# Four-layer graph network on one core: order of the joint pass, one product for layer three, earlier sums

**Profiler page.** One profiled execution on the slowest core, in us unless ns is written; L12 is line 12 of the kernel. 1 busy time (PEld: TensorE's weight loads), 2 busy tenths in 40 slices (PEclk: granted clock), 3 DMA queues, 4 the chain that ended last, 5 costly groups with the idle time before them and its releaser, 6 DMA issues.

```text
span 2553.2 us, 36090 instructions
## 1 busy us (share of the span) xinstructions
PE 1934.2 (76%) x10529; PEld 1483.8 (58%) x10529; DVE 1535.7 (60%) x2999; ACT 1027.5 (40%) x2103; POOL 1621.2 (63%) x1639
## 2 busy tenths in 40 slices
PE   2888887887887777766556788875787777887885
PEld 1556555655655566655545666664565566666664
DVE  4345454554554699987767888874655555434433
ACT  0444444444444455643333565652333333222221
POOL 5777777777777566667777477745777200776323
PEclk9999999999999899988888999997777666555555
DMA  4343333333333244444444333321111111121110
GB/s 106 62 65 69 69 69 69 69 69 69 69 69 69 71 114 128 116 111 110 109 108 113 83 77 76 78 64 32 37 40 25 36 29 37 37 57 42 35 44 20
DMA packets 240473, 175.57 MB, mean 69 GB/s; under 512 B 104547, under 2 KB 201430, under 8 KB 240342
## 3 DMA queue, kind: packets, MB, share of 16 engines
q1 hardware_dynamic: 189226, 143.14, 22.2%
q0 software_dynamic: 51200, 31.92, 7.6%
HBM read 117.40 MB, written 62.26 MB: 70 GB/s over the span
## 4 chain that ended last, share of the span: by engine, by line
POOL 32%; PE 24%; DVE 20%; issue 18%; ACT 3%; DMA 2%; DVEq 1%; SPq 0%; POOLq 0%; ACTq 0%
PE bank L791 15%; POOL e_rows L680 15%; POOL slot_table L684 8%; POOL src_spread L680 8%; DVE d_x L1100 6%; PE bank L782 5%; DVE d_var L1094 4%; PE bank L884 2%; DVE d_u L1109 2%; ACT d_sq L926 2%; DVE d_inv L1097 1%; DVE e_hidS L1094 1%; DVE e_new L1100 1%; DVE e_var L1094 1%; PE bank L860 1%
## 5 line engine op out<-in xcount | busy, mean ns | idle before, releaser
L680 POOL DMA_INDIRECT e_rows<-in_x_dram,index_all x400 | 395.8, 990 | 145.0 <-issue 121.3
L684 POOL DMA_INDIRECT out_dram<-node_all,index_all x200 | 199.9, 999 | 345.4 <-DMA out_dram<-d_x 170.6
L926 ACT ACTIVATE d_sq<-d_u 125x512 f32<-125x512 f32 x400 | 245.2, 630 | 267.6 <-DVE d_u L1124 134.8
L1094 DVE TENSOR_REDUCE d_var<-d_sq 125x8 f32<-125x512 f32 x400 | 262.7, 677 | 37.9 <-ACT d_sq L926 36.5
L1100 DVE TENSOR_TENSOR d_x<-d_u,d_inv 125x512 f32<-125x512 f32 x400 | 277.1, 693 | 13.7
L1109 DVE TENSOR_TENSOR d_u<-bank,bias 125x512 f32<-125x512 f32 x300 | 201.2, 686 | 117.6 <-PE bank L791 113.4
L938 ACT ACTIVATE d_rowsT<-bank 128x500 f32<-128x500 f32 x300 | 164.9, 583 | 256.6 <-PE bank L782 256.6
L680 POOL DMA_INDIRECT node_all<-edge_rows,source_all x200 | 202.9, 1015 | 96.6 <-issue 63.7
L680 POOL DMA_INDIRECT slot_wide<-slot_table,index_all x200 | 193.8, 969 | 109.9 <-issue 57.3
L680 POOL DMA_INDIRECT src_spread<-spread_table,source_all x200 | 196.4, 982 | 105.0 <-issue 61.9
L684 POOL DMA_INDIRECT slot_table<-edge_all,index_all x200 | 216.1, 1081 | 60.9 <-issue 60.9
(11 more groups left out here) (212 smaller groups left out, 4511.2 us busy)
## 6 DMA issues: line engine op xcount, KB each, us to landing
e_mask<-same_row SPq DMA_DIRECT2D x100, 250.0 KB, 4.4
d_rows<-in_x_dram SPq DMA_DIRECT2D x100, 224.0 KB
out_dram<-d_x SPq DMA_DIRECT2D x100, 224.0 KB
e_mask<-forget_row SPq DMA_DIRECT2D x50, 250.0 KB, 3.4
edge_rows<-e_hidS SPq DMA_DIRECT2D x50, 227.5 KB
edge_rows<-e_new SPq DMA_DIRECT2D x50, 224.0 KB
e_rows<-edge_rows SPq DMA_DIRECT2D x50, 224.0 KB
e_rows<-in_x_dram,index_all POOLq DMA_INDIRECT x400
```

The costliest lines, as they stand in the source:

```text
L680: pool.indirect_dma_start(out=o, out_offset=None, in_=table, in_offset=bass.IndirectOffsetOnAxis(ap=idx_col, axis=0)).then_inc(s, 16)
L684: pool.indirect_dma_start(out=table, out_offset=bass.IndirectOffsetOnAxis(ap=idx_col, axis=0), in_=i, in_offset=None, bounds_check=N - 1, ...
L926: act.activation(o_sq, u, ACT.Square).then_inc(squared, 1)
L1094: dve.tensor_reduce(o_var, i_sq, AX.X, ALU.add).then_inc(summed, 1)
```

**Starting point.**

| | before |
|---|---|
| median of 3 runs | 2538.86 us (2534.81 to 2548.05) |
| the profiled execution's own time | 2554.87 us |
| its span | 2553.2 us |
| busy: TensorE (PE) | 1934.2 us, 76% |
| busy: VectorE (DVE) | 1535.7 us, 60% |
| busy: ScalarE (ACT) | 1027.5 us, 40% |
| busy: GpSimd (POOL) | 1621.2 us, 63% |

**Reference program.**

```python
x = _layernorm(x + _L0_gnn_ref(x, src, dst, edge_attr, ...))   # message MLP, segment sum, update MLP
x = _layernorm(x + _L1_gnn_ref(x, src, dst, W, b))             # segment sum of feat[src], then W
x = _layernorm(x + _L2_gnn_ref(x, src, dst, gamma, beta))      # norm by the spread of node and neighbours
x = _layernorm(x + _L3_gnn_ref(x, edge_index, ...))            # relu(edge linear), segment max, + x @ W_res + b_res
return x
# x: (100000, 64) f32; src, dst: (25000,) i32, sorted by dst; _L3 in short:
msg = relu(concatenate([x_i, x_j - x_i]) @ W_edge + b_edge)
agg = where(isfinite(segment_max(msg, dst)), ..., 0.0)
return agg + x @ W_res + b_res
```

**Modification.** Five things are altered. In layer 2 VectorE scales the rows of step t + 1 right after the norm of step t (`scale`), and no longer at the start of its own step. In layer 3 the scan and the sum behind it come in the first turn in place of the second, and the bias three turns after them. The relu of layer 3 is written by ScalarE into the lower half of the row tile, under the 64 rows that the product with `w_l3` reads, so that one product per tile with a stacked weight (`w_last`) takes the place of two. The spread is worked at lone block 27 in place of 29, and SyncE stores its table there. SyncE in the one-block steps of layer 1 (called layer two in counting from one) loads both chunks before it stores.

```diff
--- before.py
+++ after.py
@@ -46,6 +46,7 @@
     N_PLAIN = 12
     TWICE = 10
     ALONE = 30
+    SPREAD_AT = 27
     D1 = D + 1
     LOW = -3.0e38
     assert BLOCKS == 4 * STEPS and NT == 2 * HALF and D2 == 128 and HID == 128
@@ -87,6 +88,7 @@
         w_l2_dense = sb("w_l2_dense", [128, 128])
         w_l3 = sb("w_l3", [128, 128])
         w_pair = sb("w_pair", [128, 128])
+        w_last = sb("w_last", [128, D])
         w_xj = sb("w_xj", [128, D])
         w_raw = sb("w_raw", [128, 4, D])
         row_mean = sb("row_mean", [128, 8])
@@ -381,16 +383,19 @@
             with eng.Fori(TWICE, STEPS - 1) as t:
                 step1(t, 1)
             step1(STEPS - 1, 1)
-            with eng.Fori(0, ALONE - 1) as t:
+            with eng.Fori(0, SPREAD_AT) as t:
                 dense_step("alone", base[2] + t)
-            dense_step("alone", base[2] + ALONE - 1, [spread()])
+            dense_step("alone", base[2] + SPREAD_AT, [spread()])
+            with eng.Fori(SPREAD_AT + 1, ALONE) as t:
+                dense_step("alone", base[2] + t)
             step3(0, last=False)
             with eng.Fori(1, FULL) as t:
                 step3(t)
             for t in range(FULL, DRAINED):
                 step3(t)
-            with eng.Fori(DRAINED, STEPS) as t:
+            with eng.Fori(DRAINED, STEPS - 1) as t:
                 step3(t, blocks=0)
+            step3(STEPS - 1, blocks=0)
             step3(STEPS, mix=False, blocks=0)
 
         def again(eng, s, per, t):
@@ -524,6 +529,14 @@
 
             def step1(t, blocks):
                 first = base[1] + (2 * t if blocks == 2 else TWICE + t)
+                if blocks == 1:
+                    for c in range(2):
+                        load(1, t, c)
+                    load_dense(first)
+                    store_dense(first - 5)
+                    for c in range(2):
+                        store(1, t - 1, c)
+                    return
                 for c in range(2):
                     load(1, t, c)
                     if c < blocks:
@@ -566,13 +579,18 @@
             load_dense(base[2])
             store_dense(base[2] - 5)
             all_stored(1)
-            with sp.Fori(1, ALONE) as t:
+            with sp.Fori(1, SPREAD_AT + 1) as t:
+                load_dense(base[2] + t)
+                store_dense(base[2] + t - 5)
+            load_dense(base[2] + SPREAD_AT + 1)
+            sp.wait_ge(spread_dve, DVE_STAGE["spread_ready"])
+            sp.dma_start(spread_table[:, 0].rearrange("(g t m) -> t g m", g=2, t=HALF),
+                         spread_both[:, :, :, :].rearrange("t g p k -> t g (p k)")).then_inc(spread_out, 16)
+            store_dense(base[2] + SPREAD_AT - 4)
+            with sp.Fori(SPREAD_AT + 2, ALONE) as t:
                 load_dense(base[2] + t)
                 store_dense(base[2] + t - 5)
             step3(0, last=False)
-            sp.wait_ge(spread_dve, DVE_STAGE["spread_ready"])
-            sp.dma_start(spread_table[:, 0].rearrange("(g t m) -> t g m", g=2, t=HALF),
-                         spread_both[:, :, :, :].rearrange("t g p k -> t g (p k)")).then_inc(spread_out, 16)
             with sp.Fori(1, FULL) as t:
                 step3(t)
             for t in range(FULL, DRAINED + 1):
@@ -884,7 +902,7 @@
                 pe.matmul(b1[:, 0:CE], w_pair[:, :], e_rowsT[c][:, :], start=True, stop=True).then_inc(vz[c], 1)
                 yield
                 pe.wait_ge(z_relu[c], t + 1)
-                products(b1, D, ((e_rowsT[c], w_l3[:, 0:D]), (e_hid[c], center2[:, 0:D])), prod[c])
+                products(b1, D, ((e_rowsT[c], w_last[:, :]),), prod[c])
 
             def spread():
                 q_bank, own_bank, row_bank, col_bank = bank[4:8]
@@ -1004,7 +1022,8 @@
                 act.activation(e_rowsT[c][:, :], e_bank[c][1][:, 0:CE], ACT.Copy).then_inc(rowsT[c], 1)
                 yield
                 act.wait_ge(z_in[c], t + 1)
-                act.activation(e_hid[c][0:D, :], e_msg[c][:, :], ACT.Relu, bias=col_be[:, :]).then_inc(z_relu[c], 1)
+                act.activation(e_rowsT[c][D:D2, :], e_msg[c][:, :], ACT.Relu, bias=col_be[:, :]).then_inc(z_relu[c], 1)
+                yield
                 yield
                 yield from tail(3, t, c)
 
@@ -1061,6 +1080,7 @@
                 center(center2[a:b, a:b], ident[a:b, a:b], a, b)
                 link(dve.tensor_tensor(w_raw[a:b, 3, :], w_raw[a:b, 2, :], ident[a:b, a:b], ALU.add))
                 center(w_l3[a:b, a:b], w_raw[a:b, 3, :], a, b)
+                link(dve.tensor_copy(w_last[a:b, :], (w_l3, center2)[h][a:b, a:b]))
                 link(dve.tensor_scalar(w_gamma[a:b, a:b], center2[a:b, a:b], col_gamma[a:b, :], None, ALU.mult))
                 link(dve.tensor_scalar(w_l2_dense[a:b, a:b], center2[a:b, a:b], row_mean[a:b, 2:3], None, ALU.mult))
             for l in range(4):
@@ -1206,14 +1226,18 @@
                 yield
                 yield from tail(1, t, c)
 
-            def layer2(t, c):
+            def scale(t, c):
                 dve.wait_ge(got_spread[c], 16 * CT * t + 16 * CT)
                 dve.wait_ge(spread_dve, DVE_STAGE["spread_kept"])
                 dve.wait_ge(own_rows[c], 32 * (STEPS + t) + 32)
                 wide = lambda a: tile_cols(a, t, c).unsqueeze(2).to_broadcast([P, CT, D])
                 dve.tensor_tensor(e_src[c][:, :, 0:D], e_rows[c][:, :, 0:D], wide(own_spread), ALU.mult)
                 dve.tensor_tensor(e_src[c][:, :, D:D2], node_tiles(t, c), wide(src_spread), ALU.mult).then_inc(scaled[c], 1)
-                yield
+
+            def layer2(t, c):
+                if isinstance(t, int) and t == 0:
+                    scale(0, c)
+                    yield
                 dve.wait_ge(mix_out[c], t + 1)
                 both = e_u[c][:, :, :].rearrange("p (q k) d -> p q (k d)", k=2)
                 out_rows = e_bank[c][0][0:P, :].rearrange("p (q m) -> p q m", q=CT)
@@ -1223,14 +1247,17 @@
                 dve.wait_ge(tr[c], L[3].n0 + t)
                 yield from norm(e_var[c][:, :], e_sq[c][:, :, :], e_inv[c][:, :], e_std[c][:, :], e_new[c][:, :, :],
                                 e_u[c][:, :, :], mix_sq[c], mix_sum[c], mix_std[c], mix_inv[c], mix_new[c], t + 1)
+                if not (isinstance(t, int) and t == STEPS - 1):
+                    scale(t + 1, c)
 
             def layer3(t, c):
                 b1 = e_bank[c][1]
-                yield
                 dve.wait_ge(vz[c], t + 1)
                 scan(3, t, c, e_agg[c], b1[0:D, 0:CE], e_agg[1 - c], D, ALU.add, ALU.max)
                 dve.wait_ge(scanned[c], L[3].n0 + t + 1)
                 dve.tensor_tensor(e_msg[c][:, :], b1[D:D2, 0:CE], e_agg[c][0:D, :], ALU.add).then_inc(z_in[c], 1)
+                yield
+                yield
                 yield
                 bias_rows(3, t, c)
                 yield
```

**Estimate beforehand.** TensorE was taken to bound the last 14 steps, with waits on VectorE. Savings of 64 + 2 + 24 + 12 = 102 us, less some for the clock, gave 2440 us, between 2395 and 2495.

**After the run.** Change in run time: -6.1%.

| | before | after |
|---|---|---|
| median | 2537.21 us (4 runs) | 2384.56 us (4 runs, 2382.89 to 2386.13) |
| ratio to before | | 0.939, interval 0.9362 to 0.9419 |
| span of the profiled execution | 2553.2 us | 2381.2 us |

The kernel is 152.7 us faster.

What follows compares the result with a forecast made beforehand.

Steps and rivals of the forecast that it cites:

- Bound by TensorE in the last steps, with two waits on VectorE: Last 14 steps, no dense block: 27.30 us each, TensorE busy 22.80 us, waiting on VectorE 3.27 and 1.24 us.
- Eight products of layer three go, 3.5 us: Layer three in a step without dense work: eight of sixteen products, about 0.44 us each, are dropped, saving 3.5 us.
- The transposes of the new rows still wait about 3 us for the bias: Steps without dense work: layer three's bias follows norms and scaling on VectorE, so TensorE still waits about 3 us.
- The clock, "less some": Whole kernel: the 102 us of summed savings are reduced by some for TensorE's clock, giving 2440 us.
- Steps with dense work, 24 us: Twelve dense-work steps: VectorE is the longer way; 1.5 us saved on each of eight, 3 us on four draining ones.
- The spread two blocks earlier, 12 us: Before the joint pass: two lone blocks cover the eight spread gathers the first joint step needs, saving about 12 us.
- The loads of layer two are worth nothing: Layer two: the other order of loads gains nothing, since GpSimd gathers there without pause.
- The way to a slower kernel: Bias behind twelve VectorE operations holds TensorE 5 us longer in 25 steps, low clock adds 3 us: 2565 us; slower 0.04.

**Why the forecast fell short.**

**The main cause.** The kernel is faster because in the joint pass VectorE norms and scales the rows of layer 2 while TensorE still works on layer 3, and TensorE, held up less, gets the higher clock for more of its time. In the steps without dense work this is 8.37 us per step: 3.43 us are matmuls of layer 3 that are gone, 2.39 us are shorter waits, and 2.55 us are the same matmuls at the higher clock for more of the time. With the new order and still two products of layer 3, and with the earlier spread and loads, which are worth about 12 us, the kernel took 2391.17 us, 0.9394 of before (0.9356 to 0.9433); the whole change took 2384.56 us, 0.939 (0.9362 to 0.9419). The single product alone gave 2469.11 us, 0.9704 (0.9665 to 0.9742). The two overlap: each shortens the same stretch between the end of layer 2's products and the next transposes.

| means over twelve steps without dense work, us | step | TensorE busy | waits | clock |
|---|---|---|---|---|
| before | 27.30 us | 22.80 | 4.50 | 0.56 |
| single product alone | 23.88 us | 19.37 | 4.51 | 0.57 |
| single product, bias behind the norms, scaling late | 20.48 us | 17.93 | 2.56 | 0.62 |
| new order with two products | 19.31 us | 19.31 | 0 | 0.68 |
| the change | 18.93 us | 16.82 | 2.11 | 0.66 |

**Where the forecast missed.** It had 98.9 us of savings (2538.86 to 2440 us), and the medians gave 152.7 us. Of the 54 us between them 42 us lie in the last 14 steps, which have no dense work: 66 us forecast, 107.8 us in the traces.

**Bound by TensorE in the last steps, with two waits on VectorE: right.** The step was 27.30 us with 4.50 us of waits, and both waits were those that the change touched.

**Eight products of layer three go, 3.5 us: right in size.** Alone, this took 3.43 us of busy time and 3.42 us off the step. But put on top of the new order it is worth 0.38 us, since TensorE then waits for VectorE's bias anyway. As a sum of parts the forecast did not see that overlap.

**The transposes of the new rows still wait about 3 us for the bias: mis-sized.** The mechanism was right, as the releaser changed from the norm to the bias of layer 3. The wait is 2.1 us. All waits fell by 2.39 us per step where the forecast had 1.4 us (4.9 less 3.5); over 13 steps that is 13 us.

**The clock, "less some": the step that failed.** The forecast put a step at 22.4 us, gave the clock no term of its own and took some 3 us off the total saving for it. It was a gain, and a large one. TensorE's busy time fell by 5.98 us, 3.43 us of them for the product; the other 2.55 us are the same matmuls at the higher level for more of the time (19.37 us busy with the single product alone, 16.82 us with the change), 33 us over 13 steps. Before, the granted clock stood at 0.50 until 8.5 us after the transposes of the new rows began, with a gap of 1.24 us on the way, and was high for 3.4 us. After, in two steps looked at, it rose 3.8 and 5.7 us after that and was high for 6.8 and 3.4 us, and ten of twelve steps were of the first, shorter kind. That a gap there delays the rise was shown by adding a wait to the order with two products, where TensorE had none: 1.31 us of gap per step made the step 3.86 us longer, with the clock down from 0.68 to 0.59, and the kernel 80.7 us slower. Beside the wait of 2.11 us that the changed kernel keeps, 0.87 us more of waiting took the clock only from 0.66 to 0.64. How the 2.55 us divide between the gap that is gone and the shorter wait was not tested. The Trainium skill, "TensorE: Matmul & The Clock Gate", section "HAM oscillation — how this bites in real kernels", describes a loop in which TensorE idles between bursts of matmuls, in waits for DMA of about 3 to 5 us, which puts the gate back to half rate, so that each burst starts cold. This case agrees in part: the bursts do start at the lower level, but a gap of only 1.31 us mattered, and the clock was low before it came; where the clock was high, in the dense blocks worked alone ahead of the joint pass, waits of 1.34 us in each left it at 1.00.

**Steps with dense work, 24 us: too small.** From step 0 to step 12 the joint pass took 414.0 us before and 367.6 us after, 46.4 us less. Part of that is the profiled execution of the kernel before, which ran 18 us above its median; what the medians leave for these steps beside the other terms is about 33 us (an estimate: 152.7 less 107.8 less 12). The waits of TensorE did stay (9.1 us before and 9.4 us after, means of five steps). The forecast held that VectorE has the longer way there and that the bias, now behind the dense norms, takes most of the gain back. But before, VectorE itself waited 3.33 and 1.32 us at the bias for the products of layer 3, so they stood on its path. The single product alone brought steps 2 to 8 from 36.82 to 34.01 us, the new order alone to 33.88 us, and both together to 34.02 us: either is enough there, and both give no more. Why the step is this long in all three was not tested. In the four draining steps (8 to 12) the fall was from 126.5 to 100.1 us, where 12 us had been forecast; with the single product alone they took 108.0 us, with the new order and two products 103.8 us. Nothing was tested in them.

**The spread two blocks earlier, 12 us: right in kind, and 8.3 us in size.** The first joint step no longer waits for the gathers of the spreads; between the sum that opens the spread and the first sum of the joint pass 8.3 us went. **The loads of layer two are worth nothing: nearly.** While it gathers GpSimd is as busy as before, but the way from its last gather of layer 1 to the first gather of nodes became about 4 us shorter. Both put back together cost 11.8 us by medians that were not taken side by side.

**The way to a slower kernel** was the bias behind twelve VectorE operations. It does now end TensorE's wait, but most of the operations ahead of it now run beside the products of layer 3 and not behind them. The 2565 us given for it do not follow from its terms: 8 us more in each of 25 steps are 200 us, which gives about 2637 us with 102 us saved.

**What to carry to other kernels.**

In a loop where two engines hand over to each other, look for work that the one waited for could do while the other is still busy with something else; two edits that shorten the same handover must not be added up. Give a stretch in which TensorE's granted clock is at its lower level a term for the clock: take the busy time at both levels from rows, and ask whether the change removes a gap there. Before a wait is put between two bursts of matmuls, even one for something that is needed soon anyway, compare the granted clock with and without it.

**What the runs showed of the hardware.**

- A gap of 1.31 us per step, at a place where the granted clock was 0.50, cost 3.86 us per step. In the two steps looked at, one of each kernel, the clock rose 9.0 us after the transposes of the new rows began, and not 2.6 us after.
- Where the clock was high such a gap did not lower it: over 80 us of the dense blocks worked alone, with a wait of 1.34 us in each 9.9 us, it was 1.00.
- Steps without dense work come in a few lengths and not in all between. Over twelve of them, from transposes to transposes, every step of the kernel before took 27.2 to 27.3 us, and with the single product alone 23.8 to 23.9 us. In the kernel after ten took 18.3 to 18.5 us and two 21.1 to 21.2 us. The means in the table above mix such lengths. What sets them was not tested.
- TensorE's clock also falls while it is busy without any pause: in the order with two products it was busy 231.72 of 231.72 us at a mean clock of 0.68. In a step of that kernel it fell 9.0 us after the transposes of the new rows began, among the products of layer 2 that alternate with the one-row bias product. What makes it fall there was not tested.
